# Batch attention's prologue: head 0's operands read in the first stage's last tiles, the expert choice made there, 16 bit counts, ranks taken between the group maxima

### What does this kernel compute?

```
xn = layernorm(x)
Q, K, V = xn @ Wq.T + bq, xn @ Wk.T + bk, xn @ Wv.T + bv      # 16 heads of 8
scores = einsum('bqhd,bkhd->hbqk', Q, K)                      # per head: 32 x 256 x 256
attn = softmax(scores, axis=1)                                # over the 32 batches
heads = einsum('hbqk,bkhd->bqhd', attn, V)
logits = xn @ gate_w.T + gate_b                               # 8 experts
top1 = argmax(logits)                                         # each token goes to one expert
```

### What was edited?

**Operands.** SP reads the first half of head 0 in the first stage, one 192 KB DMA behind the stores of each of its last six tiles; the wait for the stores moves into the next stage, ahead of the second half, which comes in two quarters (`b_q2` counts the first of them). The wait for `xn0_d` moves behind the pads.

**Choice.** The one-hot is made by DVE in the first stage: 48 of 64 columns after tile 11, 16 after tile 15. It is 16 bit, and lies where `wqkv` comes later. The counts and ranks are 16 bit matmuls into `pO`.

**Order.** PE starts with two idle matmuls and the first group. The counts, the ranks and DVE's arithmetic on them stand between groups. Unit 0's second pass no longer waits for unit 1's maxima: units 1 and 2's groups stand between its small groups. DVE's clearing of `pO` comes last and is waited for by the first multiplication with V.

**Others.** The pads are plain DMAs of SP, each to an address that SP loads from `pad`, ahead of `xr`. ACT's nine small loads come one each behind units 4 to 12. The last piece of V follows unit 0's `mh`. The last stage counts its stores on one semaphore in place of four.

```diff
+        oh = wqkv[:, 0:NS * E // 2].bitcast(BF16).rearrange("p (n e) -> p n e", e=E)
...
+        def load_part(sp, h, s, n, at, size, done):
+            if n < NPART:
+                sp.dma_start(qk[s][n:KROWS:NPART, 0, at:at + size],
+                             qs_d[:, bass.ds(h, 1), at:at + size].squeeze(1)).then_inc(done, 16)
+            else:
+                r = NPART * DK * (n - NPART)
+                sp.dma_start(qk[s][r:r + NPART * DK, 1, at:at + size],
+                             ks_v[bass.ds(h, 1), :, at:at + size].squeeze(0)).then_inc(done, 16)
...
                     store_parts(t - 6, t % 2)
-                for s in range(2):
-                    sp.wait_ge(a_pd[s], 16 * NT)
-                for q in range(4):
-                    sp.wait_ge(a_xnd[q], 4 * NT)
+                    n = t - NT
+                    if n == 0:
+                        for s in range(2):
+                            sp.wait_ge(a_pd[s], 8 * NT)
+                        settle(sp, settled)
+                    load_part(sp, 0, 0, n, 0, HT, b_qk[0][0])
...
-                sweep(NT, body, 4)
+                for t in range(NT):
+                    body(t, t % 4)
+                    if t in CHOOSE_AFTER:
+                        i = CHOOSE_AFTER.index(t)
+                        choose_experts(CHOOSE_AFTER[i - 1] + 1 if i else 0, t + 1)
...
                 sweep(NT, body, 4)
+                keep_busy(pX[:, 0, :], 6)
...
-                load_q(0, 0, 0)
-                load_k(0, 0, 0)
-                load_k(0, 0, 1)
-                load_q(0, 0, 1)
-                load_q(1, 1, 0)
-                load_k(1, 1, 0)
+                for s in range(2):
+                    sp.wait_ge(a_pd[s], 16 * NT)
+                settle(sp, settled)
+                for at, done in ((HT, b_q2), (HT + QT, b_qk[0][1])):
+                    for n in range(NPART, 3 * NPART):
+                        load_part(sp, 0, 0, n % (2 * NPART), at, QT, done)
+                load_q(sp, 1, 1, 0)
+                load_k(sp, 1, 1, 0)
                 sp.wait_ge(v_st, 16 * (len(V_AT) + 1))
                 load_v(0, 0)
                 load_v(1, 1)
...
+                pad_copies(sp)
+                for q in range(4):
+                    sp.wait_ge(a_xnd[q], 4 * NT)
+                settle(sp, settled)
                 sweep(H, body)
...
-                pe.wait_ge(b_z, 1)
-                count_before()
-                keep_busy(pA[:, 0:BG, :].rearrange("p b q -> p (b q)"), 10)
-                for j in range(2):
-                    s1_waits(0, 0, j)
-                    for g in range(NM):
-                        s1_group(NM * j + g, 0, 0, j, g)
-                        if j == 0 and g == 0:
-                            pe.wait_ge(b_row, 1)
-                        keep_busy(pB[:, 1, :, :].rearrange("p b q -> p (b q)"), 5)
+                keep_busy(warm, 2)
+                s1_waits(0, 0, 0)
+                s1_group(0, 0, 0, 0, 0)
+                count_hits()
+                keep_busy(warm, 5)
+                s1_group(1, 0, 0, 0, 1)
+                keep_busy(warm, 4)
+                pe.wait_ge(b_q2, LOADS)
+                s1_group(NM, 0, 0, 1, 0)
+                count_before()
                 sweep(H, body)
...
-                act.wait_ge(b_row, 1)
                 nc.scalar.preload_act_table_set("natural_log_exp_and_others")
                 high_part(0, 0)
-                high_part(1, 1)
+                store_v(act, VPART * len(V_AT))
...
                 pad_fill(pool)
+                low_part(0, 0)
...
-                for u in range(3):
-                    low_part(u, u)
                 pad_tags(pool)
-                pad_rows(pool)
+                low_part(1, 1)
+                low_part(2, 2)
```

More of the change, by code:

```diff
@@ L322, in _ @@
                 pool.memset(below[:], 1.0).then_inc(a_const, 1)
-                pool.wait_ge(a_const, CONSTS + 3)
-                pool.affine_select(out=below[:], in_=below[:], compare_op=ALU.is_gt, fill=0.0, base=0,
-                                   pattern=[[1, P]], channel_multiplier=-1)
+                pool.memset(belowb[:], 1.0).then_inc(a_const, 1)
+                pool.memset(onesb[:], 1.0)
+                pool.wait_ge(a_const, CONSTS + 4)
+                for m in (below, belowb):
+                    pool.affine_select(out=m[:], in_=m[:], compare_op=ALU.is_gt, fill=0.0, base=0,
+                                       pattern=[[1, P]], channel_multiplier=-1)
                 pool.iota(thr[:], [[P, NS * TOPK]], base=0, channel_multiplier=0,
@@ L496, in pad_tags @@
                           channel_multiplier=1).then_inc(r_fill, 1)
[L498 to L505, removed]
             def pad_copies(sp):
@@ L605, in layer_kernel @@
             pO = pb("pO", [P, NBG, P], ph)
-            b_qk = [[sem(f"b_qk{s}{u}") for u in range(2)] for s in range(2)]
             b_z = sem("b_z")
-            b_rt = sem("b_rt")
-            b_hit = sem("b_hit")
+            b_rk = sem("b_rk")
             b_cnt = sem("b_cnt")
@@ L808, in body @@
                                 pv_group(pv_s, pv_j, g + 1)
-                def count_before():
-                    ranks = pB[:, 1, :, :].rearrange("p b q -> p (b q)")
-                    pe.wait_ge(b_hit, 1)
-                    for e in range(E):
-                        ins = nc.tensor.matmul(pB[0:NS, 0, 0, e:e + 1], oh[:, :, e], ones[:, 0:1],
-                                               start=True, stop=True)
-                    ins.then_inc(b_cnt, 1)
-                    nc.tensor.matmul(ranks, below[:], oh.rearrange("p n e -> p (n e)"), start=True, stop=False)
+                counts = pO[0:NS, 0, 0:E]
@@ new lines, in _, with count_hits @@
+                sums = pO[:, 0, E:2 * E]
+                ranks = pO[:, NBG // 2:NBG, :].rearrange("p b q -> p (b q)")
+                warm = pB[:, 1, :, :].rearrange("p b q -> p (b q)")
+                def count_hits():
+                    pe.wait_ge(b_hit, 2)
+                    for e in range(E):
+                        ins = nc.tensor.matmul(counts[:, e:e + 1], oh[:, :, e], onesb[:, 0:1], start=True, stop=True)
+                    ins.then_inc(b_cnt, 1)
+                def count_before():
+                    nc.tensor.matmul(ranks, belowb[:], oh.rearrange("p n e -> p (n e)"), start=True, stop=False)
@@ L819, in count_before @@
                     pe.wait_ge(b_before, 1)
-                    nc.tensor.matmul(ranks, ones[0:NS, :], before.rearrange("p n e -> p (n e)"),
+                    nc.tensor.matmul(ranks, onesb[0:NS, :], before.rearrange("p n e -> p (n e)"),
                                      start=False, stop=True)
-                    nc.tensor.matmul(pB[:, 0, 1, 0:E], ones[0:NS, :], total[:], start=True, stop=True)\
+                    nc.tensor.matmul(sums, ones[0:NS, :], total[:], start=True, stop=True)\
@@ L869, in body @@
                         u = 4 * h + j
-                        more = j < 2 or not is_last(h, H)
+                        more = u > 0 and (j < 2 or not is_last(h, H))
                         v, vj = u - 1, (j + 3) % 4
@@ L906, in _ @@
+                group_max(2, 0)
+                take_rows()
+                group_max(2, 1)
+                unit_max(2, 2)
                 dve.memset(pO[:], 0.0).then_inc(b_z, 1)
-                choose_rows()
-                parts = table_parts(dve)
                 parts[0]()
-                for u in range(2):
-                    for g in range(NM):
-                        group_max(u, g)
-                    unit_max(u, u)
                 sweep(H, body)
@@ L1851, in layer_kernel @@
             f_2 = sem("f_2")
-            f_out = [sem(f"f_out{i}") for i in range(4)]
+            f_out = sem("f_out")
             block = ph.enter_context(nc.Block())
@@ L1905, in _ @@
                 sweep(NT, body, 4)
-                for s in range(4):
-                    act.wait_ge(f_out[s], 4 * NT)
+                act.wait_ge(f_out, 16 * NT)
 _INS = ['L0_attn_x', 'L0_attn_Wq', 'L0_attn_bq', 'L0_attn_Wk', 'L0_attn_bk', 'L0_attn_Wv', 'L0_attn_bv',
```

156 lines of the change are left out of this document (97 added, 59 removed).

### What did one profiled run look like?

How to read it: one execution, slowest core, us unless ns; L and a number is a source line. 1 busy time by engine, 2 the same in 40 slices (tenths; PEclk the granted TensorE clock), 3 DMA queues, 4 the chain that set the end, 5 groups by cost and what they waited for, 6 DMA issues and landing times. The chain is left out here.

```text
span 1535.3 us, 41490 instructions
## 1 busy us (share of the span) xinstructions
PE 1345.0 (88%) x14592; PEld 1057.5 (69%) x14593; DVE 1063.1 (69%) x1847; ACT 821.2 (53%) x1820; POOL 1045.2 (68%) x763
## 2 busy tenths in 40 slices
PE   6867999999999999996699968989999699999960
PEld 4635666666666666664589966776777699999960
DVE  5638999999999999998656535756744333333329
ACT  7824777777777777775234425533344244444430
POOL 6734999999999999999344435477777444444430
PEclk9969999999999999999699979999999899999985
DMA  6876233433333443313254431011111122222228
GB/s 215 296 216 164 71 92 95 99 97 94 95 99 98 99 100 100 93 30 130 76 159 144 146 106 56 22 51 58 41 44 44 46 67 67 66 65 65 66 86 286
DMA packets 112207, 155.16 MB, mean 101 GB/s; under 512 B 17856, under 2 KB 85696, under 8 KB 107200
## 3 DMA queue, kind: packets, MB, share of 16 engines
q1 hardware_dynamic: 78496, 106.64, 25.5%
q0 software_dynamic: 13344, 27.92, 5.5%
q10 hardware_dynamic: 20224, 18.65, 3.8%
HBM read 95.33 MB, written 57.82 MB: 100 GB/s over the span
## 5 line engine op out<-in xcount | busy, mean ns | idle before, releaser
L1035 POOL TENSOR_TENSOR V<-Ex,R 128x4096 f32<-128x4096 f32 x64 | 477.3, 7458 | 14.8 <-ACT R L955 14.7
L964 ACT ACTIVATE Ex<-pB 128x512 f32<-128x512 f32 x512 | 305.2, 596 | 115.1 <-PE pB L754 96.7
L847 DVE TENSOR_REDUCE mg<-pA 128x128 f32<-128x2048 f32 x128 | 292.1, 2282 | 9.4 <-PE pA L734 9.4
L865 DVE TENSOR_REDUCE Z<-Ex 128x64 f32<-128x2048 f32 x128 | 291.0, 2276 | 7.2 <-ACT Ex L964 7.2
L1120 POOL DMA_INDIRECT y_d<-x1yb,x1xb x136 | 131.6, 968 | 151.4 <-DVE x1yb L1257 144.9
L764 PE MATMUL pO<-V,Vh 128*8 128x128 f32 x4096 | 161.8, 279 | 14.1 <-POOL V L1035 14.1
L1797 POOL DMA_INDIRECT xs_d<-d_xn,d_idx x128 | 130.9, 1023 | 42.1 <-issue 35.3
L1257 DVE COPY x1yb<-x1pY 128x128 f32<-128x128 f32 x136 | 39.7, 292 | 161.2 <-PE x1pY L1154 161.2
L749 PE MATMUL pB<-mh,identb 128*128 128x512 bf16 x386 | 148.7, 385 | 0.2
L749 PE MATMUL pB<-ml,identb 128*128 128x512 bf16 x386 | 146.5, 379 | 0.0
L1143 PE MATMUL x1pU<-x1xT,x1w1s 128*128 128x128 f32 x1088 | 145.1, 277 | 0.2 <-ACT x1xT L1181 0.2
(11 more groups left out here) (268 smaller groups left out, 2554.1 us busy)
## 6 DMA issues: line engine op xcount, KB each, us to landing
w<-qs_d SPq DMA_DIRECT2D x48, 192.0 KB
w<-ks_d SPq DMA_DIRECT2D x48, 192.0 KB
qk<-qs_d SPq DMA_DIRECT2D x48, 192.0 KB
qk<-ks_d SPq DMA_DIRECT2D x48, 192.0 KB
x1xb<-xs_d SPq DMA_DIRECT2D x136, 64.5 KB
f_ye<-y_d SPq DMA_DIRECT2D x16, 512.0 KB, 4.8
qs_d<-parts SPq DMA_DIRECT2D x16, 384.0 KB, 3.0
ks_d<-parts SPq DMA_DIRECT2D x16, 384.0 KB, 3.1
```

Source lines behind the costliest of these rows:

```text
L847: dve.tensor_reduce(mg[:, :, g], pA[:].rearrange("p b q -> p q b"), AX.X, ALU.max).then_inc(b_red, 1)
L865: dve.tensor_reduce(Z[:, j % 2, q], Ex[:, j, q, :], AX.X, ALU.add).then_inc(b_sum, 1)
L964: act.activation(Ex[:, j, :, BG * g:BG * (g + 1)], pB[:, g % 2, :, :].rearrange("p b q -> p q b"), ACT.Exp).then_inc(b_exp, 1)
L1035: pool.tensor_tensor(En[:, j % 2, :, :].rearrange("p b q -> p q b"), Ex[:, j, :, :], R[:, j % 2, :].unsqueeze(2).broadcast_to([P, P, B]), ...
```

### How long did it take before?

| | us |
|---|---|
| median of three runs | 1535.37 |
| lowest, highest | 1533.78, 1540.93 |
| the profiled execution's own time | 1537.03 |
| its span | 1535.3 |
| busy: PE, DVE, ACT, POOL | 1345.0, 1063.1, 821.2, 1045.2 |
| mean granted clock of TensorE | 0.948 |

### Did it help?

Change in run time: -0.5%.

Medians of twenty runs each: 1537.13 us before (1530.99 to 1541.60), 1528.94 after (1524.52 to 1533.67). The ratio is 0.995, 95% interval 0.9938 to 0.9962: 7.7 us faster, between 5.8 and 9.5. The profiled execution took 1527.70, its span is 1526.0 against 1535.3.

A forecast was written before the change was run, and what follows sets the result against it. DVE, full in batch attention, was taken as the bound. First maximum 103.4 plus 21.7 plus 0.65 put unit 3's first group maximum at 125.75, 10.0 earlier; off the median 1535.37 that gives 1525.4, called 1525 us, range 1520.5 to 1532.

The forecast's parts named there:

- Two co-critical chains: Attention's start: late operand loads and choice, ranks, idle matmuls end together near 113 us; removing either alone gains almost nothing.
- the mark: Start of unit 3's first group maximum in attention, 135.76 us before; forecast at 125.75, 10.0 earlier.
- the dip that the prediction left in: Attention, 150 to 160 us before: clock 0.83, DVE busy 8.92 in place of 9.96; 1 us left in, ±1 held.
- The choice at tile 11: First stage, DVE: first choice costs 2.90 us, `rem` 2.02 late; tile 14's delay taken as 2.0, bounds 0 and 2.9.
- ACT's two casts wait for it: First stage: ACT's casts wait for `rem`, 2.02 us late, so V's store and tile 12's stores are issued late.
- the wait of 5.62: ACT's wait at tile 14 for `ks_d`, until 85.77 us before; claimed not to absorb the choice's 2 us delay.
- nothing is lost in the tail: Rival, first stage's end: the wait swallows the 2.02 us, clock stays 2.4 GHz; gain 13.8, 1521.5 us; chance 0.13.
- the tail stretches: Rival, first stage's tail: four loads each delay the stores behind them by 1.4 us; gain 4.4, 1531 us; chance 0.20.
- Landing and T0: Attention's start: first half's operands land at 101.1 us; T0, the first group maximum's start, at 103.4, before 114.42.
- T0 to the mark: Attention's first groups: 21.7 us plus 0.65 for a late second group, against 21.34 before; counts fit into PE's 1.16.
- the prediction's own sign of being wrong: Attention's start: the forecast is wrong if PE is at 0.5 clock beyond the second group.
- what a change of the prologue is worth is how much earlier DVE gets there: Batch attention: DVE is full, the stage's length fixed, so the 10.0 us at the mark comes off the total.

The follow-up runs named there:

- e1: The kernel before, with only head 0's first six operand loads moved into the first stage's tail; ratio to before 0.9993.
- e2: The changed kernel, with the six first-half operand loads put back to the start of attention; 1541.76 us, ratio to before 1.0025.
- e9: The kernel before, with ten idle matmuls in each of PE's two stops in layer 1's dense stage; ratio to before 0.9976.
- e4: The changed kernel, with eight idle matmuls in place of two at attention's start; ratio to before 0.9944.
- e3: The changed kernel, with the whole choice made at attention's start in place of at tiles 11 and 15; 1529.93 us, ratio to before 0.9948.
- e5: The changed kernel, with ten idle matmuls in each of PE's two stops in layer 1's dense stage; 1524.07 us, ratio to before 0.9901.
- e6: The changed kernel, with the choice at attention's start and eight idle matmuls there in place of two; 1529.09 us, ratio to before 0.9931.
- e8: The changed kernel as it is, run again for a second profile; ratio to before 0.9951.
- e12: e7 with ten idle matmuls in place of four ahead of attention's third group; 1520.65 us, ratio to before 0.9882.
- e7: The changed kernel, with choice and eight idle matmuls at attention's start, ten in each of two dense-stage stops; 1523.59 us, ratio to before 0.9904.
- e11: The changed kernel with choice and eight idle matmuls at attention's start and both dense-stage stops filled, e7's program run again; ratio to before 0.9912.

### Why was the prediction right, and where it was not?

- **What bounds.** Two co-critical chains, each worth nothing alone: e1 and e2 show it. The loop kept its length: 9.97 of 10 us of DVE, and the gain at the mark was still there, 1.2 larger, at the last maximum. Those 1.2 are the dip that the prediction left in: before lost 1 us of DVE to it; in after the clock dipped to 0.83 in 130 to 140 and DVE was busy 9.97. They are chance and not the change: from the mark to the last maximum e9, with before's prologue, took 558.54, as after 558.43, and e4, with after's, 559.51, as before 559.68.
- **The choice at tile 11.** Priced at 2.90, it took 3.77 (70.66 to 74.43); 0.84 of it is one operation, 1.40 long beside 0.56 for its neighbours. Its delay of tile 14, taken as 2.0, was 1.97, and that is luck: `rem` was 2.80 late for 2.02, the stores 3.09, and 1.1 of this was made up between their issue and their landing. The step "ACT's two casts wait for it" is true but did not set the stores; DVE's statistics and POOL's steps behind them did. That the wait of 5.62 would not swallow the delay was right; the case "nothing is lost in the tail" is out.
- **Loads in the tail.** Taken as 0; e1 and e3 show 0.1. The rival "the tail stretches" is out.
- **Landing and T0.** Stage end 97.9 for 99.4, landing 100.6 for 101.1, T0 102.49 for 103.4; 0.88 of this is a first stage that was that much ahead at tile 11's logits already. 1.2 GHz for the first two groups was right.
- **T0 to the mark.** 23.13 for 22.35. The mis-sized term is the second group: 5.00 after T0 in place of 4.1. Counts (1.12), five idle matmuls (2.31) and sixteen matmuls (1.91) stand one after the other on PE; the prediction had put the counts into PE's pause, which at 1.2 GHz there isn't. That and the early T0 cancel by luck: the mark was forecast at 125.75 and came at 125.62. And 23.13 is one of two outcomes: e5, with the same prologue, took 26.46 at a granted clock of 0.61 in 108 to 124, which is the prediction's own sign of being wrong (PE at 0.5 beyond the second group) and which after's profile does not show.
- **SP.** `xr` at 136.63, before the 138 allowed; the pads took 8.09; the scatter followed POOL's product at once. ACT's small loads cost nothing to see.
- **The sum.** 10.0 was forecast, 9.3 came in the span and 7.7 (5.8 to 9.5) in the runs. The 1525 stood on a median before of three runs; off the 1537.13 of twenty the same 10.0 gives 1527.1, against 1528.94. The step that failed is the one that carried the mark's gain to the end unchanged ("what a change of the prologue is worth is how much earlier DVE gets there"): the dense stage took 4.2 back, 2.1 net in the two profiles. PE waited there as long as before (3.18, 3.20), and ran at 1.2 GHz afterwards.

**Open.** Why the dense stage's clock falls after the stop of 3.2 us in all six profiles of after and its variants that have the stop (after, e2, e3, e4, e6, e8) and not in the two with before's prologue (before, e1). The sixteen matmuls behind it take 2.59 to 3.79 us in the six, 2.05 in the two. The stop of 2.2 to 2.3 us ahead of the third count parts nobody: behind it the same sixteen take 3.08 to 3.78 in all eight. The instructions are the same in the same order. The time at which the stage is reached is hardly it, since e2 comes to the count within 0.7 us of before (1048.87, 1049.54) and loses 4.2, nor the chip, since e1 to e4 ran on one. The Trainium skill, "TensorE: Matmul & The Clock Gate", section "What's actually happening", says that the gate follows PE's recent activity in a rhythm that does not start with the kernel; the chance falls in the prologue (four of nine) fit that, a fall in every profile of one program does not by itself.

### What carries over to other kernels?

Where two chains end together, cut both or neither, and price the cut at the end of each stage behind it, not at the first mark. Where PE stops for two or three us in a stage in which others wait for it, fill the stop with idle matmuls into a free bank: ten in each of two stops gave after 4.8 to 5.8 us and before 1.6 in the traces of that stretch, some 7 and 3.7 in the runs. The best version found is e12, after with the choice at the start of attention, PE kept at work in four places: 0.9882 of before, 18 us (15 to 21), some 10 below after.

### What did the runs show of the hardware?

- One program's prologue can differ by 4.7 us between executions with the granted clock (e7 and e11: T0 to the mark in 21.60 and 26.32, clock 1.00 and 0.58 in 108 to 124).
- A DVE multiplication of 384 fp32 columns took 1.40 us in place of 0.56 beside POOL's work on `parts`, whose two took 2.64 in place of 2.27; so in each profile that has the choice at tile 11. The multiplication ends 0.4 us behind POOL's two (73.24, 72.83), as if it had waited for the second of them; the reduction and the comparison before it, beside the same work, took 0.55 and 0.56. Why was not tried.
- Six loads of 192 KB, spread over a stage's last tiles, delayed it by 0.1 us (e1, e3), although the DMA's share was 1.03 in 80 to 85 us of after.
